# Receptance from z2 by split weights, scores of four row groups interleaved, gates late, on eight Trainium2 cores

## The chip, the cores and the metric

The kernel runs on the 8 cores of one Trainium2 chip. Cores 2b and 2b+1 work on batch element b of four: both compute all 256 tokens up to z2, and each the second half of the work for its own 128 tokens only. There is no exchange between cores. Time is device microseconds of the slowest core. Each core has TensorE (PE), VectorE (DVE), ScalarE (ACT), GpSimd (POOL) and SyncE (SP), each with its own instruction queue, in order; they are tied together by semaphores.

## What is computed

Two layers on x of 4 x 256 tokens x 256 channels. Cut to what matters:

```
x = x + attn0(wkv(x, f, f, w, u, cond))            # 16 heads, softmax
x = x + ffn0(wkv(x, f, f, w2, u2, cond))           # router: 2 of 8 experts, then w3
x = x + attn1(wkv(x, f, f, w3, u3, cond))          # 32 heads of 8, linear attention
x = x + fp8_matmul(wkv(x, f, f, w4, u4, cond))

wkv:   num, den = scans forward and backward over the tokens; sigmoid(r) * num / den * gain
attn1: xx = shift(z) - z; xr = z + xx * maa_r; r = xr @ Wr.T      (k, v, g likewise)
       y  = (r k.T * decay mask) v + r state * decay;  out = (groupnorm(y) * silu(g)) @ Wo.T
ffn0:  logits -> softmax -> top 2 -> w1, b1, w2, b2 of the chosen; gelu; weighted sum; @ w3.T
```

## The kernel before

It is written by hand, engine by engine: each of the blocks `sync`, `gpsimd`, `scalar`, `tensor` and `vector` is a list in the order in which its engine runs it. Channels lie on the partitions in two halves (index `k`, `kb` or `o`; NB = 2), tokens along the free axis. PSUM has eight banks `bk(0)` to `bk(7)`, and `pair(i)` is two of them.

**The head.** SP and ACT issue the loads at once. `small` (decays, gains and such) comes first on ACT's queue, then the identity, then `offset`, one integer: the first token of the core's own half. VectorE waits for `small`, then makes the four scans of layer 0's denominator and numerator. TensorE meanwhile runs `keep_warm(13)` (L571: products of a zero tile into a bank nobody reads) and then sums the denominator's scans with identity products (L580 to L587); `den_max` (L949) reads these sums, two halves, three products each. After them come the reciprocal and `z0`, on which the first attention hangs.

**First attention to z1.** Scores of four row groups (32 partitions each) are interleaved (L564), row maxima are taken (L998, L1006) and turned back into q (`max_into_q`, L1013). `wvm`, a mean of the v weights for later, stands in between (L1037, L1038). Then come exponentials, weighted values, normalisation (`rden`, `znrm`), the quotient of the next layer (L1051), sigmoid and `z1` (L1075). GpSimd has parts of the wkv sums; after `own_tokens` it multiplies layer 2's denominator by its reciprocal (L368) and clears `vm` (L372).

**Router.** TensorE multiplies z1 with the switch weights (L726), VectorE adds up the rows (L1082, L1084), TensorE sums over partitions (L733); VectorE adds the bias (`logit`, L1086), takes the two largest and their indices, and gathers each chosen expert's weights by comparing indices with `iota`, multiplying and adding over the experts (L1096, L1100), in two parts. `bd1` and `bd2` are block-diagonal matrices of them; TensorE uses them in L743 and L748, with a gelu on ScalarE between. L754 is the last part of w3, from which sigmoid and `z2` (`zpad`, L1154) come.

**Second attention.** VectorE makes the difference of shifted and plain z2 for the own tokens, then twelve mixes (`mix`, L1149, 128x128 each): two of `mixr`, two of `mixk`, four of `mixv`, two more of `mixk`, and after `rm` and `rdec` two of `mixg`. TensorE stays warm with `keep_warm(11, 4)` and then makes r1 of `mixr`, k1, v, then scores. `rm` is r1 masked to one head of four at a time (L1176). `rwkv_scores(n)` makes a quarter of the scores: half `kb`, row groups `2 rp` and `2 rp + 1`, eight products. VectorE multiplies each quarter with the decay mask (`decay_scores`, L1199, 128x1024) and puts layer 3's scans, `kdec`, `state` and the gate terms (L1220) between. `rwkv_out(kb)` (L827, L834) makes y of one half from the state and the masked scores. GpSimd starts its part of layer 3 (L376 to L381) when `rm`'s first half is there.

**Tail.** ScalarE squares y, TensorE averages (`variance`, L843), ScalarE takes logarithm, exponential and square, VectorE scales (`yn`), TensorE applies Wo (L865), a table load and the last sigmoid follow on ScalarE, then the fp8 steps on VectorE, one product and the output. `x2`'s own half is picked by two 0/1 matrices `pick` (L853).

## Time and profile before

| | us |
|---|---|
| median of 3 runs | 88.03 (87.8 to 88.11) |
| the profiled execution | 88.17 |
| its span, slowest core (core 0) | 86.1 (cores: 85.5 to 86.1) |
| PE busy | 72.2 (84%) |
| DVE busy | 73.0 (85%) |
| ACT busy | 48.7 (57%) |
| POOL busy | 23.5 (27%) |

The span runs from the first to the last instruction of the core; 2.1 us of the profiled execution lie around it. All times below are from the span's start. A PE group "x8" of float32 products is four products, as each leaves two records. A duration contains the drain; back to back, the next starts earlier. "idle before" and the engine and tile behind the arrow say what ended a wait.

### The profile page before, as it was taken

The page shows a single profiled execution, that of the slowest core. Times are in us where ns is not written, and L with a number is a line of the kernel's source. Part 1 is how long each engine was busy: PE and PEld are TensorE (multiplying, and loading weights), DVE is VectorE, ACT ScalarE, POOL GpSimd, SP SyncE. Part 2 cuts the span into 40 slices and gives each one's busy share as a digit, 9 for nine tenths or more (in the row PEclk, how much of TensorE's full clock was granted, in tenths as well). Part 3 has the DMA queues.
Part 4 walks back from the last instruction along what each step waited for, and adds up shares of the span by engine and source line. Part 5 has one row for each costly group of instructions (what it writes and reads, how often), then busy time and mean ns, then how long its engine had stood idle before and what let it go on. Part 6 is the DMA issues. An engine that isn't in the chain of part 4 may idle for free.

```text
span 85.8 us, 1642 instructions; the slowest of 8 cores (85.5 to 86.1 us)
## 1 busy us (share of the span) xinstructions
PE 72.0 (84%) x602; PEld 49.1 (57%) x602; DVE 73.0 (85%) x180; ACT 48.8 (57%) x113; POOL 23.5 (27%) x32
## 2 busy tenths in 40 slices
PE   4965976899999695998998999899999999977210
PEld 2312634684754362566684587674877979866110
DVE  0089999999959999999899689897999999985790
ACT  0555176599999969799596009956013093418300
POOL 7100000000799999700550000000039101920000
PEclk9999999999999999999999999999999999999985
DMA  0659899998980000099998000000000000000001
GB/s 7 181 115 174 218 293 342 315 328 297 303 332 19 0 0 0 8 141 221 206 218 183 15 0 0 0 0 0 0 0 0 8 0 4 0 0 0 0 0 61
DMA packets 2457, 8.56 MB, mean 100 GB/s; under 512 B 402, under 2 KB 1298, under 8 KB 1938
## 3 DMA queue, kind: packets, MB, share of 16 engines
q1 hardware_dynamic: 1872, 6.23, 24.8%
q0 software_dynamic: 288, 2.10, 12.7%
q10 hardware_dynamic: 290, 0.14, 0.6%
q8 instruction: 4, 0.07, 0.3%
q14 instruction: 3, 0.02, 0.1%
HBM read 8.33 MB, written 0.13 MB: 99 GB/s over the span
## 4 chain that ended last, share of the span: by engine, by line
PE 50%; DVE 32%; ACT 7%; DMA 4%; issue 3%; DVEq 1%
PE bank L564 5%; PE bank L797 5%; DMA small<-in_small 4%; PE bank L605 4%; PE bank L558 4%; PE bank L766 4%; PE bank L834 3%; PE bank L773 3%; DVE fwd_even L906 3%; ACT L403 3%; PE bank L571 3%; DVE bwd_even L904 3%; DVE row_max L1006 3%; DVE row_max L998 3%; PE bank L748 2%
## 5 line engine op out<-in xcount | busy, mean ns | idle before, releaser
L409 ACT ACTIVATE wmask<-consts,numbers 128x128 f32<-128x128 f32 x32 | 9.9, 395 | 0.8 <-DVE numbers L977 0.8
L403 ACT ACT_TABLE_LOAD x6 | 7.7, 1283 | 2.4 <-issue 2.3
L571 PE MATMUL bank<-still 128*128 128x512 bf16 x24 | 7.1, 460 | 1.1 <-POOL still L314 1.1
L326 POOL TENSOR_TENSOR eu<-eu,fk 128x512 f32<-128x512 f32 x2 | 2.5, 1272 | 19.6 <-DVE bwd_odd L904 19.6
L558 PE MATMUL bank<-consts_bf 128*128 128x512 bf16 x24 | 6.7, 381 | 1.4 <-DVE q_heads L1013 1.4
L459 ACT ACTIVATE probs<-bank 128x1024 f32<-128x1024 f32 x6 | 5.8, 1023 | 1.4 <-PE bank L564 1.3
L376 POOL TENSOR_TENSOR eu<-eu,fown 128x256 f32<-128x256 f32 x1 | 0.7, 729 | 19.5 <-DVE rest L1176 19.5
L906 DVE TENSOR_TENSOR_SCAN fwd_even<-numbers,seq 128x256 f32<-128x256 f32 x8 | 5.8, 745 | 0.0
L571 PEld LDWEIGHTS bank<-still 128*128 128x128 bf16 x24 | 2.7, 115 | 4.8 <-issue 2.2
L904 DVE TENSOR_TENSOR_SCAN bwd_even<-seq,numbers 128x255 f32<-128x255 f32 x8 | 5.2, 665 | 0.0
L906 DVE TENSOR_TENSOR_SCAN fwd_odd<-numbers,seq 128x256 f32<-128x256 f32 (+1 forms) x8 | 5.2, 675 | 0.0
L904 DVE TENSOR_TENSOR_SCAN bwd_odd<-seq,numbers 128x255 f32<-128x255 f32 (+1 forms) x8 | 5.1, 668 | 0.0
L558 PEld LDWEIGHTS bank<-consts_bf 128*128 128x128 bf16 x24 | 2.2, 97 | 4.7 <-DVE q_heads L1013 2.3
L1199 DVE TENSOR_TENSOR probs<-bank,wmask 128x1024 f32<-128x1024 f32 x4 | 4.8, 1208 | 0.0
L998 DVE TENSOR_REDUCE row_max<-bank 128x4 f32<-128x1024 f32 x4 | 4.8, 1210 | 0.0
L797 PE MATMUL bank<-rest,q_heads 32*128 32x128 f32 x64 | 4.6, 283 | 0.0
L797 PEld LDWEIGHTS bank<-rest,q_heads 32*128 32x128 f32 x64 | 3.9, 186 | 1.0 <-issue 0.7
L605 PE MATMUL bank<-z,weights 128*128 128x256 f32 x16 | 3.9, 386 | 0.2 <-DVE z L971 0.2
L921 DVE TENSOR_SCALAR numbers<-small 128x8 f32<-128x8 f32 x1 | 0.2, 170 | 4.3 <-DMA small<-in_small 4.3
L605 PEld LDWEIGHTS bank<-z,weights 128*128 128x128 f32 x16 | 2.9, 189 | 1.1 <-DVE z L971 0.6
L564 PE MATMUL bank<-k_heads,q_heads 32*128 32x256 f32 (+1 forms) x64 | 3.5, 341 | 0.0
L564 PE MATMUL bank<-q_heads,k_heads 32*128 32x256 f32 (+1 forms) x64 | 3.5, 341 | 0.0
(232 smaller groups left out, 185.2 us busy)
## 6 DMA issues: line engine op xcount, KB each, us to landing
switch<-in_switch SPq DMA_DIRECT2D x1, 2048.0 KB, 15.5
wmask<-in_own POOLq DMA_DIRECT2D x2, 1024.0 KB, 12.0
weights<-in_weights SPq DMA_DIRECT2D x1, 1280.0 KB, 18.3
weights<-in_weights SPq DMA_DIRECT2D x1, 768.0 KB, 7.4
weights<-in_weights SPq DMA_DIRECT2D x1, 512.0 KB, 9.3
consts<-in_consts SPq DMA_DIRECT2D x1, 345.0 KB, 8.5
fk<-in_fside SPq DMA_DIRECT2D x1, 256.0 KB, 3.4
x<-in_x SPq DMA_DIRECT2D x1, 256.0 KB, 3.2
```

Of the source, the lines that this page charges most:

```text
L403: A.add_instruction(mybir.InstLoadActFuncSet(name=nc.get_next_instruction_name(), act_func_set_id=which))
L409: A.activation(wmask[:, h], const("negd"), ACT.Exp, scale=lam[:, h:h + 1]).then_inc(s["wmask"], 1)
L459: A.activation(probs[:, 2 * u + rp], pair(base + 2 * rp)[:].rearrange("p (b n) -> p b n", b=2), ACT.Exp, scale=D0 ** -0.5).then_inc(s["pro ...
L558: mm(four(base + g, n), identb, mask[kind].unsqueeze(1).to_broadcast([P, 512 // n, n]), start=True, stop=False)
L564: last = mm(four(base + g, n)[:, b], left(rows, e, c), right(rows, e, c), start=False, stop=(b == len(blocks) - 1), tile_position=(32 * g, 0))
L571: mm(bk(at), still[:, 0:P], still[:], start=True, stop=True)
L605: last = mm(bk(at)[:, 0:T], mat(name + "0")[:, k, o * P:(o + 1) * P], z0[:, k], start=(k == 0), stop=(k == NB - 1))
L797: last = mm(pair((4, 0)[n % 2])[:, 512 * rr + e * P:512 * rr + (e + 1) * P], kown[rows, kb], rm[rows, kb, e], start=True, stop=True, tile_ ...
L904: return V.tensor_tensor_scan(b, seq[:, m, k, 1:T][:, ::-1], decay.to_broadcast([P, T - 1]), 0.0, ALU.add, ALU.mult)
L906: return V.tensor_tensor_scan(f, decay.to_broadcast([P, T]), seq[:, m, k], 0.0, ALU.mult, ALU.add)
L998: V.reduce_max(wide_max(kb, rp), pair(base + 2 * rp)[:].rearrange("p (g e t) -> p g e t", g=2, e=2), axis=X).then_inc(s["max_done"], 1)
L1199: V.tensor_tensor(masked[:, n].rearrange("p r n -> p (r n)"), pair((4, 0)[n % 2])[:], wmask[:, h:h + 8].rearrange("p h t -> p (h t)"), ALU ...
```

## The change

Receptance: Wr is split by ScalarE into Wr scaled by 1 - maa_r (in place) and `wr_back`, scaled by maa_r. r1 is then the first on z2 plus the second on z2 shifted by one token, eight products instead of four, and `mixr` goes. TensorE reads z2 and x2 at the core's own offset, for which it loads `offset` into a register, ahead of `keep_warm(13)`; the warmers before r1 are 2 instead of 11. Router: the expert weights lie as one row per expert and input; one comparison makes a 0/1-masked copy `hot`, and a product with the 0/1 matrix `place` spreads it over the partitions. `pick` goes: x2 is added with the identity. `wvm`'s scaling is folded into `wvc`. Layer 1's quotient is split in halves, the first ahead of the normalisation; GpSimd's product of layer 2 moves behind its clearing of `vm` and waits for `lg_full`, the switch product; one scan of layer 3 moves ahead of the logits; the cast of w8 moves ahead of the router. Second attention: `mixk` and `mixv` of the own tokens come first, `rm` and `rdec` follow as soon as r1 is there, the other mixes after them; scores are made by half, 16 products over four row groups; `rwkv_out` is split; the gate terms and the `iscale` operations come late.

On TensorE at the very start, before:

```order
L548 UNCONDITIONAL_BRANCH
L571 MATMUL bank<-still 128x512 x13
L580 MATMUL bank<-fwd_even,consts 128x256
L584 MATMUL bank<-bwd_even,consts 128x256
L587 MATMUL bank<-eu,consts 128x256
```

and now:

```order
L557 UNCONDITIONAL_BRANCH
L583 TENSOR_LOAD offset
L583 ISA x2
L580 MATMUL bank<-still 128x512 x13
L591 MATMUL bank<-fwd_even,consts 128x256
L595 MATMUL bank<-bwd_even,consts 128x256
L598 MATMUL bank<-eu,consts 128x256
L591 MATMUL bank<-fwd_even,consts 128x256
```

The register load stands ahead of the warmers (`still`), and the warmers ahead of the sums of `fwd_even`, `bwd_even` and `eu`.

On TensorE in the second attention (`zaug` holds mixk and mixv, `rest` is rm, the first `q_heads` is kown), before:

```order
L571 MATMUL bank<-still 128x512 x11
L766 MATMUL bank<-probs,weights 128x128 x4
L766 MATMUL bank<-zaug,weights 128x128 x4
L773 MATMUL bank<-wvc,zaug 128x256 x4
L797 MATMUL bank<-rest,q_heads 128x128 x8
L773 MATMUL bank<-weights,zaug 128x256 x2
L797 MATMUL bank<-rest,q_heads 128x128 x8
L766 MATMUL bank<-probs,weights 128x128 x4
L817 MATMUL bank<-den,znrm 128x128 x2
```

and now, from the last of the eight products of r1:

```order
L798 MATMUL bank<-k_heads,wr_back 128x128
L783 MATMUL bank<-zaug,weights 128x128 x4
L789 MATMUL bank<-wvc,zaug 128x256 x2
L815 MATMUL bank<-rest,q_heads 128x128 x16
L789 MATMUL bank<-weights,zaug 128x256 x2
L789 MATMUL bank<-wvc,zaug 128x256 x2
L783 MATMUL bank<-probs,weights 128x128 x4
L836 MATMUL bank<-den,znrm 128x128 x2
L815 MATMUL bank<-rest,q_heads 128x128 x16
```

Scores come 16 at a time, twice, instead of 8 at a time, four times; v is split in two, and only its own half is ahead of the scores.

On VectorE between z2's difference and the first masked scores (`rest` is rm, the first `q_heads` is rdec, `zaug` mixk and mixv, `probs` at L1149 mixr and mixg), before:

```order
L1161 TENSOR_TENSOR probs<-k_heads 128x2x128
L1149 SCALAR_TENSOR_TENSOR zaug<-probs,small,k_heads 128x128 x8
L1176 TENSOR_TENSOR rest<-bank,small 128x512 x2
L1179 TENSOR_TENSOR q_heads<-bank,wp 128x256
L1149 SCALAR_TENSOR_TENSOR probs<-probs,small,k_heads 128x128 x2
L1187 CAST numbers<-iscale_bf 128x1
L1188 TENSOR_SCALAR numbers<-numbers,small 128x1
L1189 RECIPROCAL numbers<-numbers 128x1
L1190 TENSOR_SCALAR numbers<-numbers 128x1
L1199 TENSOR_TENSOR probs<-bank,wmask 128x1024
```

and now:

```order
L1182 TENSOR_TENSOR probs<-k_heads 128x2x128
L1160 SCALAR_TENSOR_TENSOR zaug<-probs,small,k_heads 128x128 x2
L1187 TENSOR_TENSOR rest<-bank,small 128x512 x2
L1190 TENSOR_TENSOR q_heads<-bank,wp 128x256
L1160 SCALAR_TENSOR_TENSOR zaug<-probs,small,k_heads 128x128 x4
L1160 SCALAR_TENSOR_TENSOR probs<-probs,small,k_heads 128x128 x2
L1205 TENSOR_TENSOR probs<-bank,wmask 128x1024
```

Six of the eight mixes now stand behind `rm`; the four `iscale` operations (L1187 to L1190 in the numbering of before) have left.

The diff, cut to its core:

```diff
             own_tokens(1)
             pool.wait_ge(s["eukv"], 3)
-            pool.wait_ge(s["rec"], 2)
-            G.tensor_tensor(eu[:, 2, 1], fwds[0][:, 1], rec[:, 2], ALU.mult).then_inc(s["rec_used"], 1)
             pool.wait_ge(s["st_full"], len(ST_UNITS))
             G.memset(zpad[:, :, 0:1], 0.0).then_inc(s["zpad_padded"], 1)
             pool.wait_ge(s["av_full"], len(GROUPS))
+            pool.wait_ge(s["t_full"], NB)
             G.memset(vm[:].rearrange("p g e c -> p (g e c)"), 0.0).then_inc(s["vm_cleared"], 1)
+            pool.wait_ge(s["rec"], 2)
+            pool.wait_ge(s["lg_full"], 1)
+            G.tensor_tensor(eu[:, 2, 1], fwds[0][:, 1], rec[:, 2], ALU.mult).then_inc(s["rec_used"], 1)
             pool.wait_ge(s["rm"], 1)
...
+            link(A.activation(keep_r, col(MAA_COL["r"], NB), ACT.Copy, scale=-1.0, bias=1.0))
+            for k in range(NB):
+                link(A.activation(wr_back[:, k], mat("r1")[:, k], ACT.Identity, scale=col(MAA_COL["r"] + k), bias=0.0))
+                A.activation(mat("r1")[:, k], mat("r1")[:, k], ACT.Identity, scale=keep_r[:, k:k + 1],
+                             bias=0.0).then_inc(s["wr"], 1)
...
+            pe.wait_ge(s["in_offset"], 16)
+            own = pe.value_load(offset[0:1, 0:1], min_val=0, max_val=OWN)
             pe.wait_ge(s["still"], 1)
             keep_warm(13)
...
+                if o == 0:
+                    pe.wait_ge(s["in_expert"], 16)
+                    pe.wait_ge(s["hot"], 1)
+                    pe.wait_ge(s["in_consts"], 16)
+                    mm(bk(1)[:, 64:64 + TOPK * EB], const("place"), hot[:].rearrange("p k c -> p (k c)"), start=True,
+                       stop=True).then_inc(s["chosen_full"], 1)
...
-            keep_warm(11, 4)
-            pe.wait_ge(s["mixr"], NB)
-            channels(0, "r1", lambda k: mixr[:, k]).then_inc(s["r1_full"], 1)
+            keep_warm(2, 4)
+            for k in range(NB):
+                pe.wait_ge(s["wr"], k + 1)
+                pe.wait_ge(s["z2"], k + 1)
+                for o in range(NB):
+                    for n, w in enumerate((mat("r1"), wr_back)):
+                        last = mm(bk(o)[:, 0:OWN], w[:, k, o * P:(o + 1) * P], zpad[:, k, bass.ds(own + 1 - n, OWN)],
+                                  start=(k == 0 and n == 0), stop=(k == NB - 1 and n == 1))
+            last.then_inc(s["r1_full"], 1)
...
+            def rwkv_scores(kb):
+                pe.wait_ge(s["rm"], kb + 1)
+                if kb == 0:
+                    pe.wait_ge(s["kown"], 1)
+                    pe.wait_ge(s["gel"], 4)
+                    pe.wait_ge(s["rdec"], 1)
                 else:
-                    pe.wait_ge(s["kown"], 1)
-                    pe.wait_ge(s["rm"], 2)
-                    if n == 0:
-                        pe.wait_ge(s["gel"], 4)
-                    else:
-                        pe.wait_ge(s["rdec"], 1)
+                    pe.wait_ge(s["masked"], 2)
                 for e in range(GH):
-                    for rr in range(2):
-                        rows = slice(32 * (2 * rp + rr), 32 * (2 * rp + rr) + 32)
-                        last = mm(pair((4, 0)[n % 2])[:, 512 * rr + e * P:512 * rr + (e + 1) * P], kown[rows, kb],
-                                  rm[rows, kb, e], start=True, stop=True,
-                                  tile_position=(32 * (2 * rp + rr), 0))
-                last.then_inc(s["score_full"], 1)
+                    for g in range(RG):
+                        rows = slice(32 * g, 32 * g + 32)
+                        last = mm(pair((4, 0)[g // 2])[:, 512 * (g % 2) + e * P:512 * (g % 2) + (e + 1) * P],
+                                  kown[rows, kb], rm[rows, kb, e], start=True, stop=True, tile_position=(32 * g, 0))
+                        if e == GH - 1 and g % 2 == 1:
+                            last.then_inc(s["score_full"], 1)
...
+            tokens(2, wvc[:], mixv, 1).then_inc(s["v1_full"], 1)
             rwkv_scores(0)
             pe.wait_ge(s["mixk"], 2)
-            tokens(3, mat("k1"), mixk, [0]).then_inc(s["kT_full"], 1)
-            rwkv_scores(1)
+            tokens(6, mat("k1"), mixk, 0).then_inc(s["kT_full"], 1)
+            pe.wait_ge(s["mixv"], 2)
+            tokens(3, wvc[:], mixv, 0).then_inc(s["v1_full"], 1)
             pe.wait_ge(s["mixg"], 1)
...
+            def from_tokens(kb, groups):
+                pe.wait_ge(s["masked"], 2 * kb + groups[-1] // 2 + 1)
+                for e in range(GH):
+                    for g in groups:
+                        last = mm(bk(3 - kb)[32 * g:32 * g + 32, 0:OWN], vm[:, 4 * kb + g, e],
+                                  masked[:, 2 * kb + g // 2, g % 2, e * P:(e + 1) * P],
+                                  start=False, stop=(e == GH - 1), tile_position=(0, 32 * g))
+                return last
...
+            from_state(0)
+            from_tokens(0, range(RG)).then_inc(s["y_full"], 1)
+            mm(bk(OUT_BANK[0])[:, 0:OWN], ident, x2[:, 0, bass.ds(own, OWN)], start=True, stop=False)
+            from_state(1)
+            from_tokens(1, (0, 1))
             variance(0)
-            pe.wait_ge(s["pick"], 2)
+            from_tokens(1, (2, 3)).then_inc(s["y_full"], 1)
+            variance(1)
             pe.wait_ge(s["gate_terms"], 1)
-            for o in range(NB):
-                for n in range(2):
-                    mm(bk(OUT_BANK[o])[:, 0:OWN], pick[:, n], x2[:, o, n * OWN:(n + 1) * OWN], start=(n == 0),
-                       stop=False)
-            rwkv_out(1)
-            variance(1)
+            mm(bk(OUT_BANK[1])[:, 0:OWN], ident, x2[:, 1, bass.ds(own, OWN)], start=True, stop=False)
...
-            link(V.reduce_sum(wvm[:], mat("v1").rearrange("p k (h c) -> p (k h) c", c=D1), axis=X))
-            wvm_ready = step(V.tensor_scalar(wvm[:], wvm[:], 1.0 / D1, None, ALU.mult))
+            wvm_ready = step(V.reduce_sum(wvm[:], mat("v1").rearrange("p k (h c) -> p (k h) c", c=D1), axis=X))
...
+            quotient(1, 0)
...
-            quotient(1)
+            quotient(1, 1)
...
+            dve.wait_ge(s["w16"], 1)
+            link(V.tensor_scalar(w16[:].bitcast(U16), w16[:].bitcast(U16), 0x017F, 7, ALU.bitwise_and,
+                                 ALU.logical_shift_left))
+            V.tensor_scalar(wbf[:].rearrange("p k o -> p (k o)"), w16[:].bitcast(F16), 256.0, None,
+                            ALU.mult).then_inc(s["wbf"], 1)
             dve.wait_ge(s["lg_full"], 1)
             dve.wait_ge(s["in_consts"], 16)
             link(V.tensor_tensor(lmask[:], bk(0)[:, 0:T].rearrange("p (e t) -> p e t", e=E), outer(const("diagm"), E),
                                  ALU.mult))
             V.reduce_sum(lgr[:], lmask[:], axis=X).then_inc(s["lgr"], 1)
+            scan(3, 0, False, 0)
...
             link(V.max(top[:], logit[:]))
+            V.tensor_scalar(below[:], top[:], top[:, 0:1], None, ALU.subtract).then_inc(s["below"], 1)
             link(V.max_index(topi[:], top[:], logit[:]))
             link(V.tensor_copy(topf[:], topi[:]))
...
+            V.scalar_tensor_tensor(hot[:], inner(topf[:, 0:TOPK], EB), const("iota"), outer(expert[:], TOPK),
+                                   ALU.is_equal, ALU.mult).then_inc(s["hot"], 1)
+            num2 = num_times(1)
+
+            dve.wait_ge(s["chosen_full"], 1)
...
-                z2 = step(V.scalar_tensor_tensor(zpad[:, k, 1:T + 1], sig[:, 2, k], gain, ratio[:, 2, k], ALU.mult,
-                                                 ALU.mult))
-            after(z2)
+                V.scalar_tensor_tensor(zpad[:, k, 1:T + 1], sig[:, 2, k], gain, ratio[:, 2, k], ALU.mult,
+                                       ALU.mult).then_inc(s["z2"], 1)
+            dve.wait_ge(s["z2"], NB)
             link(V.tensor_tensor(diff[:, :, OWN:T], zpad[:, :, bass.ds(own, OWN)], zpad[:, :, bass.ds(own + 1, OWN)],
                                  ALU.subtract))
...
+            mix_own(mixk[:, :, OWN:T], "k").then_inc(s["mixk"], 1)
             front = step(V.tensor_tensor(diff[:, :, 0:OWN], zpad[:, :, 0:OWN], zpad[:, :, 1:OWN + 1], ALU.subtract))
...
+            mix_own(mixv[:, :, OWN:T], "v").then_inc(s["mixv"], 1)
 
             dve.wait_ge(s["r1_full"], 1)
             for k in range(NB):
-                V.tensor_tensor(rm[:, k], outer(bk(0)[:, k * OWN:(k + 1) * OWN], GH), inner(col(QUAD_COL, GH), OWN),
+                V.tensor_tensor(rm[:, k], outer(bk(k)[:, 0:OWN], GH), inner(col(QUAD_COL, GH), OWN),
                                 ALU.mult).then_inc(s["rm"], 1)
             dve.wait_ge(s["decay_rows"], 1)
-            V.tensor_tensor(flat(rdec[:]), bk(0)[:, 0:M], wp[:].rearrange("p k t -> p (k t)"),
+            V.tensor_tensor(rdec[:], pair(0)[:].rearrange("p (k n) -> p k n", k=NB)[:, :, 0:OWN], wp[:],
                             ALU.mult).then_inc(s["rdec"], 1)
-            for k in range(NB):
-                last = mix(mixg[:, k], "g", zpad[:, k, bass.ds(own + 1, OWN)], diff[:, k, OWN:T], k)
-            last.then_inc(s["mixg"], 1)
-
-
-            dve.wait_ge(s["in_iscale"], 16)
-            link(V.tensor_copy(iscale, iscale_bf[:]))
-            V.tensor_scalar(oscale, iscale, col(WS_COL), None, ALU.mult)
-            link(V.reciprocal(rscale, iscale))
-            link(V.tensor_scalar(rscale, rscale, gain, None, ALU.mult))
+            after(front)
+            mix_front(mixk, "k").then_inc(s["mixk"], 1)
+            mix_front(mixv, "v").then_inc(s["mixv"], 1)
+            mix_own(mixg, "g").then_inc(s["mixg"], 1)
+
 
             def decay_scores(n):
                 dve.wait_ge(s["score_full"], n + 1)
@@ -1202,25 +1208,23 @@
             decay_scores(0)
             dve.wait_ge(s["kT_full"], 1)
             V.tensor_tensor(kdec[:].rearrange("p (h c) -> p h c", c=D1),
-                            bk(3)[:, 0:C].rearrange("p (h c) -> p h c", c=D1), inner(dk[:], D1),
+                            bk(6)[:, 0:C].rearrange("p (h c) -> p h c", c=D1), inner(dk[:], D1),
                             ALU.mult).then_inc(s["kdec"], 1)
-
-            scan(3, 0, False, 0)
             decay_scores(1)
             scan(3, 0, False, 1)
+            scan(3, 0, True, 0)
             dve.wait_ge(s["state_full"], 1)
             V.scalar_tensor_tensor(state[:], bk(2)[:, 0:C].rearrange("p (k c) -> p k c", k=NB), second,
                                    outer(const("smask"), NB), ALU.mult, ALU.mult).then_inc(s["state"], 1)
-            scan(3, 0, True, 0)
+            scan(3, 0, True, 1).then_inc(s["scan_done"], 1)
             decay_scores(2)
-            scan(3, 0, True, 1).then_inc(s["scan_done"], 1)
+            decay_scores(3)
             dve.wait_ge(s["sig_g"], 1)
             for k in range(NB):
                 for dst, by in ((gbeta, col(BETA_COL + k)), (ggamma, gam2[:, k:k + 1])):
                     last = V.scalar_tensor_tensor(dst[:, k], sgate[:, k], by, bk(7)[:, k * OWN:(k + 1) * OWN],
                                                   ALU.mult, ALU.mult)
             last.then_inc(s["gate_terms"], 1)
```

## Rows read from the trace of the kernel before

**Rows 1.** The chain of waits, core 0: start us, us, what

```profile
0.72 3.80 DMA small<-in_small
...
11.93 0.31 DVE den L949
```

**Rows 2.** PE timeline, core 0: start us, us, engine, line, op, out<-in, count [idle before]

```profile
1.09 5.16 PE L571 MATMUL bank<-still 128*128 128x512 bf16 x13 [1.09 <-POOL still L314]
...
10.45 0.59 PE L582 MATMUL bank<-eu,consts 128*128 128x256 f32 x2
...
10.88 0.59 PE L584 MATMUL bank<-bwd_even,consts 128*128 128x256 f32 x2
```

**Rows 3.** The same view on cores 3 and 4

```profile
1.09 5.73 PE L571 MATMUL bank<-still 128*128 128x512 bf16 x13 [1.09 <-POOL still L314]
...
1.09 4.30 PE L571 MATMUL bank<-still 128*128 128x512 bf16 x13 [1.09 <-POOL still L314]
```

**Rows 4.** ACT queue's timeline, core 0

```profile
1.64 0.54 ACTq L418 DMA_DIRECT2D offset<-in_offset  x1
```

**Rows 5.** Line 1026 on DVE, the register load: ns min/median/max, first and last start us

```profile
L1026 DVEq TENSOR_LOAD <-offset x1: 556/556/556, 22.1 to 22.1; - x1
...
L1026 DVEq FUSED_REGOPS  x1: 228/228/228, 22.7 to 22.7; - x1
```

**Rows 6.** DVE timeline, core 0, first attention

```profile
31.84 1.28 DVE L1038 TENSOR_SCALAR wvm<-wvm 128x64 f32<-128x64 f32 x1
...
33.64 1.78 DVE L906 TENSOR_TENSOR_SCAN fwd_even<-numbers,seq 128x256 f32<-128x256 f32 x2
...
35.35 1.24 DVE L904 TENSOR_TENSOR_SCAN bwd_even<-seq,numbers 128x255 f32<-128x255 f32 x2
```

**Rows 7.** POOL timeline, core 0

```profile
33.03 1.26 POOL L326 TENSOR_TENSOR eu<-eu,fk 128x512 f32<-128x512 f32 x1
...
63.76 0.72 POOL L376 TENSOR_TENSOR eu<-eu,fown 128x256 f32<-128x256 f32 x1 [19.51 <-DVE rest L1176]
...
66.25 0.85 POOL L381 TENSOR_SCALAR eu<-eu 128x256 f32<-128x256 f32 x1
```

**Rows 8.** PE timeline, core 0, first attention to y

```profile
36.14 1.17 PE L564 MATMUL bank<-q_heads,k_heads 32*128 32x128 f32 x32
...
46.37 1.93 PE L726 MATMUL bank<-switch,z 128*32 128x256 f32 x32 [0.30 <-DVE z L1075]
...
54.53 1.99 PE L748 MATMUL bank<-probs,bd 128*128 128x256 f32 x8 [0.22 <-DVE bd L1128]
...
60.70 1.16 PE L766 MATMUL bank<-probs,weights 128*128 128x128 f32 x8
...
64.53 1.16 PE L797 MATMUL bank<-rest,q_heads 32*128 32x128 f32 x16
...
75.17 1.54 PE L834 MATMUL bank<-probs,vaug 128*32 128x128 f32 x32
```

**Rows 9.** DVE timeline, core 0, router to tail

```profile
49.74 0.17 DVE L1086 TENSOR_TENSOR logit<-bank,small 128x8 f32<-128x8 f32 x1 [0.48 <-PE bank L733]
...
50.62 0.63 DVE L1096 SCALAR_TENSOR_TENSOR esel<-consts,topf,expert 128x136 f32<-128x136 f32 x2
...
58.51 0.88 DVE L1154 SCALAR_TENSOR_TENSOR k_heads<-sig,numbers,ratio 128x256 f32<-128x256 f32 x2 [0.41 <-ACT sig L518]
...
60.90 2.18 DVE L1149 SCALAR_TENSOR_TENSOR zaug<-probs,small,k_heads 128x128 f32<-128x128 f32 x8
...
66.18 1.22 DVE L1199 TENSOR_TENSOR probs<-bank,wmask 128x1024 f32<-128x1024 f32 x1
...
73.66 1.22 DVE L1199 TENSOR_TENSOR probs<-bank,wmask 128x1024 f32<-128x1024 f32 x1
...
80.35 0.62 DVE L1249 SCALAR_TENSOR_TENSOR zT<-sig,numbers 128x128 f32<-128x128 f32 x2 [0.64 <-ACT sig L546]
```

**Rows 10.** Line 1149 on DVE, four mixes: ns min/median/max, first and last start us

```profile
L1149 DVE SCALAR_TENSOR_TENSOR probs<-probs,small,k_heads x4: 342/349/725, 60.0 to 64.8; 128x128 f32<-128x128 f32 x4
```

148 lines of the change are left out of this document (55 added, 93 removed).

## The prediction

> **What bounds the kernel now.** I read the busy shares first (the table above): TensorE 84% and VectorE 85% of 86.1 us. Neither is the bound throughout, so I went on to the chain of waits and to the two engines' timelines, stage by stage. Four places matter.
> The head: the chain starts with the landing of `small` at 4.52 and then lies on VectorE; `den_max(1)` at 11.93 is one of its steps, and what follows up to z0 stands behind it on VectorE [rows 1]. TensorE is early there: it starts its 13 warming matmuls at 1.09, and the sixth sum that `den_max(1)` needs runs from 10.88 to 11.47 [rows 2].
> The router: TensorE has 0.30 us idle before the switch product at 46.37 and 0.22 before the expert product at 54.53; VectorE waits 0.48 before the logits at 49.74 [rows 8, 9].
> The second attention: z2 starts at 58.51, and VectorE is then busy without a gap until the last of four masked-score products, 73.66 to 74.88 [rows 9]. TensorE fills its time too, but eleven of its matmuls there are warmers. The last group of `rwkv_out` starts 0.3 us after that product ends, and ends at 76.71 [rows 8].
> The tail from there is a chain of short steps over TensorE, ScalarE (a table load, then the last sigmoid) and VectorE, which waits 0.64 for that sigmoid [rows 9].
>
> **The change, part by part.** Times are of the profiled execution (88.17 us, its span 86.1; 88.17 is 0.14 over the median of 88.03), and "before" times stand for the place.
>
> *1. TensorE reads the offset before it warms up: +1.7 us.* In the changed kernel TensorE's first rows are a wait for the offset's DMA, a register load and then the 13 warmers, and the six sums for `den_max(1)` stand behind those. Nothing of this is in the trace of before on TensorE, so I bound it. The offset is issued at 1.64 behind `small` and the identity matrix on ScalarE's queue [rows 4]; `small`, issued at 0.72, landed 3.80 later at 4.52 [rows 1]. The offset lands between that and its own issue plus 3.80, 5.4; being four bytes, nearer to the first: I take 4.7. VectorE's load of the same register took 556 ns from 22.1 on, and 228 ns of register work followed at 22.7 [rows 5], so 0.85 to 0.95 in all. So the warmers start at about 4.7 + 0.95 = 5.65 in place of 1.09.
> On core 0 thirteen of them took 5.16 us, of which the last 0.16 is the drain of the last; on core 3 5.73, on core 4 4.30 [rows 2, 3]. The granted clock is given as 1.00 all along, but the spacing tells the level: core 3 holds 0.43 us per matmul of 512 columns, the 1.2 GHz level, all the way; the others end at half of that. I take 5.0 us: the sums start at 10.65. Six matmuls of 256 float32 columns are spaced 0.43 and the last takes 0.59 [rows 2]: 10.65 + 5 x 0.43 + 0.59 + 0.06 = 13.45 against 11.93, 1.5 us late. Core 3's value gives 2.1, core 4's 0.7. The time is that of the slowest core and eight cores draw from this spread, so I take 1.7. VectorE goes on from there without a gap to z0 and every later stage hangs on z0, so nothing gives it back; what hid the warmers before was the wait for `small`, and that cover is gone. Bounds: 0.6 (core 4's warm-up, offset at 4.6) and 2.8 (core 3's, offset at 5.4).
>
> *2. The maximum of q, head 1: 0.* The scaling of `wvm` goes: 64 elements that took 1.28 us [rows 6]. It was short work that waited for GpSimd. Behind it `max_into_q(1)` waits for a transposition anyway, so TensorE and ScalarE get less than its 1.28. But VectorE's next instructions are four scans, which stood behind GpSimd's product of 33.03 to 34.29 already (two scans in 1.78 us where two others took 1.24) [rows 6, 7]; they would now meet the same GpSimd work sooner and end where they ended. VectorE reaches the normalisation at most 0.1 us earlier. I take 0, bounds -0.6 (the scans go first) and +0.1.
>
> *3. z1: -0.35.* The quotient is halved and GpSimd's 512-element product leaves this stretch, so VectorE is ready when the sigmoid is. TensorE's idle 0.30 before the switch product is what that can give [rows 8]; 0.05 more from the start of the normalisation.
>
> *4. Router: +0.1.* The gather with two masks and a reduction becomes one 0/1 row, a small matmul with `place`, and a copy. VectorE's part gets shorter by two selections at least (0.63 [rows 9]). Two things take it back. One scan (0.6) now stands ahead of the logits in an idle stretch of 0.48 [rows 9], and GpSimd's product is let go by `lg_full`, so it runs (1.25 us) over that stretch; the scan would end 0.45 after the logits are there. And TensorE now holds the second half of the w3 part and all `bd1` products behind the small matmul, which waits for the 0/1 row: the selections began 0.88 after the logits [rows 9], and with `below` ahead and one selection to run that is 1.2. In sum TensorE starts the `bd1` products 0.6 later; they take 4 x 0.43 = 1.72, and the expert product, which had waited 0.22 for `bd2` [rows 8], now waits for nothing on VectorE and starts 0.1 later. Bounds: -0.3 (the scan isn't held) and +0.4.
>
> *5. Second attention: -2.5.* (a) Receptance no longer waits for a mixed input: TensorE starts at z2's first half, about 59.0. Eight products at 0.256 each (four products, as eight records, in 1.03 and a drain [rows 8]) give 2.05: r1 is full at 61.3, where VectorE has done the difference, both own mixes (0.27 each, eight in 2.18 [rows 9]) and is free at 61.45. (b) The `rm` products, which before stood behind the eight mixes that end at 63.0, start at 61.45 and end, with `rdec`, at 63.0. (c) Six mixes, the two mixr fewer, follow: 1.65 us of work. But GpSimd is released by the first `rm`: its four instructions, each of which reads SBUF, ran from 63.76 to 67.10 [rows 7] and now run from 62.1 to about 65.5, right over the mixes. In the trace one mix met one of them: 725 ns against 342 [rows 10], 0.38 lost. Three meetings at 0.38 are 1.15; if the mix waits each time until a GpSimd instruction is through (0.85 each [rows 7], less their gap, the first one half through), 1.9. I take 1.5, so the mixes end at 66.15. (d) The four small operations on `iscale`, the 0.67 us between the last mix's end (64.8 and 0.725 [rows 10]) and the first masked product (66.18 [rows 9]), are gone from here. The first masked product starts at 66.15, as before. (e) From there VectorE had 8.6 us to the end of the fourth, 66.18 to 74.8. One scan (0.6) was moved ahead and the gate terms behind (four of a mix's size, some 0.26 each): 7.0, so masked 4 is at 73.15 against 74.8. (f) TensorE: the scores of one half, 16 products, took 2 x 1.16, each eight over two row groups; 16 of the same size over four row groups took 1.17 in the first attention [rows 8]. So both halves of the scores cost 2.3 and not 4.6, and TensorE follows VectorE: only the last eight products stand behind masked 4 (0.75 and the drain), and y is full at 73.25 + 0.85 = 74.1, with variance(0) ahead of them on the same engine 0.1 later at most. Before: 76.71. Gain 2.5. The gate terms, now late, run 73.15 to 74.2, beside these products and the squares.
>
> *6. Tail: +0.3.* ScalarE has variance(0)'s three steps still in hand when y's second half is there (0.2). The four `iscale` operations (0.67) now lie between the last yn and the last ratio, where VectorE had the 0.64 us idle [rows 9]: 0.1. Casting w8 moved to an idle stretch near 47.5, nothing. ScalarE's four weight scalings lie in its idle five us before the router's sigmoid, and are done 9 us before r1 needs them.
>
> Sum: 1.7 + 0 - 0.35 + 0.1 - 2.5 + 0.3 = -0.75. From 88.17 that is 87.4, on the median's scale 87.3.
>
> One rule weighed against 5 (c): the row shows one mix held for 0.38 us beside a GpSimd instruction [rows 10]. The Trainium skill (SBUF — State Buffer, "SBUF: two separate sides") says that VectorE with two SBUF inputs and a GpSimd instruction that reads SBUF exclude each other for the whole instruction. By that rule three meetings cost 1.9 and the sum would come to 87.7; by the row alone, 1.15, to 86.95. The trace agrees in kind; its one meeting began when the GpSimd instruction was partly through, so it can't tell the size.
>
> **The rivals.** *A, the start costs more than the attention gives (slower).* Place: the six sums behind the warmers. Core 3's 13 warmers were at 1.2 GHz to the end [rows 3]. If on one of eight cores the rise comes later still, say after three of the six sums, these cost 0.86 each: 5.65 + 5.55 + 3 x 0.86 + 2 x 0.43 + 0.59 + 0.06 = 15.3, 3.4 late, and the sum is +0.9: 88.95. It decides from a delay of 2.45 us on, `den_max(1)` after 14.4. For it: slowest of eight, and a register load on TensorE that no row shows. Against: cores 0 and 4 rose within 5 us of starting [rows 2, 3].
> *B, cheap collisions (faster).* GpSimd's chain doesn't hold the mixes (it yields, or runs between them): masked 4 at 71.7, and TensorE, which then has its own products end to end, fills y at 72.8: 1.3 more. Or the start costs 0.6 only: 1.1 more. Either gives about 86.1, both 84.9. For it: GpSimd's four are chained, with gaps in which VectorE may get through. Against: the one collision [rows 10], the 1.28 us and the 1.78 us [rows 6], all on the same pair of engines.
> *C, no difference.* Masked 4 comes 1.2 us later than I say because the mixes lose a full 1.9 and the router another 0.4, or the dynamic reads of z2 on TensorE cost 0.1 to 0.2 each before each of eight products; then r1, `rm` and all behind are 1 us late: 88.1 to 88.3.
> *D, the interleaving doesn't do what it says*, 16 products over four row groups take 2.3 us: the second half's scores end at 71.2, when VectorE comes for them at 71.0; price 0.2 to 0.3, since VectorE is the bound. It changes the sum to 87.6 and is part of the forecast's range.
>
> **How the numbers follow.** Forecast with D 0.45 (own range 86.6 to 88.0), A 0.18, B 0.20, C 0.17. The likeliest is 87.3. For 8 in 10 the range takes in B's single cases and A's milder ones: 85.7 to 88.9. What a measurement can tell is 0.3%, 0.26 us. Faster by that (below 87.77): 0.45 x 0.93 + 0.20 = 0.62, and 0.02 of C, 0.64. Within: 0.03 + 0.09 = 0.12. Slower (above 88.29): A 0.18 and 0.06 of C, 0.24.
>
> **What would show it.** Right: warmers that start at 5.6 to 5.8; `den_max(1)` at 13.3 to 14; z0 1.5 to 2 late; then, counted from z2, r1 full 2.8 us on and `rm` started at once; mixes behind `rdec` that read 0.7 us in three places while GpSimd's four instructions run; first masked product 7.6 us after z2's start and the fourth ended 14.6 after it, against 16.3; 16 scores in 1.2. Wrong: warmers that start before 5; no mix over 0.5; VectorE idle before `rm` or before the third masked product, which would make TensorE the bound there; a half-speed sum of 0.86 on any core. If z2 comes later than 60.0, part 1 or 4 is larger than said.

## The result, and the profile after

The changed kernel takes 87.28 us (median of 6 runs, 87.08 to 87.71) beside 87.94 for the kernel before on the same chip: ratio 0.9922, 95% interval 0.9894 to 0.995. It is faster, by 0.66 us or 0.8%; 87.3 was forecast. In a later comparison it took 87.35 us. Its profiled execution took 87.71 us with a longest span of 85.9 (core 7), so 1.8 lie around it.

The profile after, core 7. First the chain of waits at the start and around it:

```profile
1.64 3.02 DMA offset<-in_offset
4.66 0.88 issue
5.54 5.55 PE bank L580 x13
```

The offset lands at 4.66, the register load takes 0.88, and the 13 warmers run from 5.54 to 11.09; they now belong to the chain. `den_max(1)` in VectorE's timeline of the kernel before, core 0 (the chain's view in [rows 1] has it at 11.93):

```profile
11.85 0.40 DVE L949 SCALAR_TENSOR_TENSOR den<-bank,sig 128x256 f32<-128x256 f32 x1
```

In the timeline after (same columns as [rows 9]) `den_max(1)` and the stages that follow:

```profile
13.72 0.42 DVE L965 SCALAR_TENSOR_TENSOR den<-bank,sig 128x256 f32<-128x256 f32 x1 [0.20 <-PE bank L595]
...
34.73 2.43 DVE L922 TENSOR_TENSOR_SCAN fwd_even<-numbers,seq 128x256 f32<-128x256 f32 x2
37.09 1.24 DVE L920 TENSOR_TENSOR_SCAN bwd_even<-seq,numbers 128x255 f32<-128x255 f32 x2
...
50.51 1.14 DVE L922 TENSOR_TENSOR_SCAN fwd_odd<-numbers,seq 128x256 f32 x1
51.57 0.13 DVE L1110 TENSOR_TENSOR logit<-bank,small 128x8 f32<-128x8 f32 x1
...
60.15 0.88 DVE L1165 SCALAR_TENSOR_TENSOR k_heads<-sig,numbers,ratio 128x256 f32<-128x256 f32 x2 [0.36 <-ACT sig L526]
...
63.06 1.28 DVE L1187 TENSOR_TENSOR rest<-bank,small 128x512 f32<-128x512 f32 x2
...
64.59 2.27 DVE L1160 SCALAR_TENSOR_TENSOR zaug<-probs,small,k_heads 128x128 f32<-128x128 f32 x4
...
67.31 1.21 DVE L1205 TENSOR_TENSOR probs<-bank,wmask 128x1024 f32<-128x1024 f32 x1
...
72.05 2.33 DVE L1205 TENSOR_TENSOR probs<-bank,wmask 128x1024 f32<-128x1024 f32 x2
```

`den_max(1)` starts at 13.72 against 11.85, 1.87 late; z0 is 1.90 late (17.96 against 16.06), z2 at 60.15 against 58.51 [rows 9]: 1.64 late. From z2 on time is won: `rm` starts 2.91 after it, the first masked product 7.16 and the fourth ends at 74.38 (the last row holds the third and the fourth), 14.23 after it (before 16.37). TensorE behind it (timeline):

```profile
62.55 0.39 PE L798 MATMUL bank<-k_heads,wr_back 128*128 x2
...
70.13 1.17 PE L815 MATMUL bank<-rest,q_heads 32*128 32x128 f32 x32 [0.51 <-DVE probs L1205]
71.59 0.49 PE L844 MATMUL bank<-q_heads 128*128 128x128 f32 x2 [0.29 <-DVE q_heads L1217]
72.01 1.08 PE L851 MATMUL bank<-probs,vaug 128*32 128x128 f32 x32
...
73.66 1.07 PE L851 MATMUL bank<-probs,vaug 128*32 128x128 f32 x16
74.66 0.49 PE L860 MATMUL bank<-eu,consts 128*128 128x128 f32 x2
75.08 1.07 PE L851 MATMUL bank<-probs,vaug 128*32 128x128 f32 x16
```

The first row is the last of r1's eight products. From the state product at 71.59 to y's end at 76.15 TensorE has no gap: 4.56 us of its own work stand between VectorE's `state` (L1217) and y. That is 16.0 after z2, against 18.2 before (76.71 [rows 8] less 58.51).

Step by step, in the profiled executions (core 0 before, core 7 after):

| | forecast | measured | how |
|---|---|---|---|
| 1 start | +1.7 | +1.9 | den_max(1) 11.85, 13.72; z0 +1.90 |
| 2 maximum of q | 0 | -0.2 | z0 +1.90, normalisation +1.68 |
| 3 z1 | -0.35 | -0.34 | switch product 46.37, 47.71 |
| 4 router | +0.1 | +0.3 | z2 +1.64, switch product +1.34 |
| 5 second attention | -2.5 | -2.2 | y less z2: 18.2, 16.0 |
| 6 tail | +0.3 | +0.36 | span's end less y: 9.39, 9.75 |

These add up to -0.2, what the two spans show (86.1, 85.9). The profiled execution of after is at the long end of its kind: `den_max(1)` starts between 11.98 and 13.72 on its eight cores, as the 13 warmers start between 4.86 and 5.58 there and take 4.28 to 5.67 us, and core 7 drew the latest. Over all runs the median of the longest span is 86.0 before and 85.45 after.

One thing is needed to read the times below. The time of a run is its longest core span and what lies around it. For the kernel before, the changed one and most others this is 1.8 us in most runs; in most runs of three of the experiments (the late GpSimd chain, the three edits, the scores by half) it is 2.4 to 2.9. Nothing in a core's trace shows that part. So I give the median of the longest span beside each time, and read mechanisms from spans and traces. Ratios and spans in the table are of fast runs alone (no die at a lower clock, within 1.5% of the kernel's fastest run), the microseconds are of all runs, which matters for the kernel of all edits only: its four fast runs out of six have a median of 83.96, not 84.52.

### The profile page after: what moved, and what is told of

It is laid out like the page before. It is cut to its first block, busy times and chain, and to the rows that moved or that the text cites. A ratio compares the mean times of both kernels' runs of the same rounds, so it can differ in the third digit from the quotient of the medians.

```text
span 85.9 us, 1650 instructions; the slowest of 8 cores (84.2 to 85.9 us)
## 1 busy us (share of the span) xinstructions
PE 68.7 (80%) x599; PEld 47.7 (56%) x599; DVE 71.2 (83%) x176; ACT 50.3 (58%) x116; POOL 24.1 (28%) x32
## 4 chain that ended last, share of the span: by engine, by line
PE 43%; DVE 37%; issue 6%; ACT 5%; DMA 4%; ACTq 1%; DVEq 1%
PE bank L580 6%; DVE fwd_even L922 5%; PE bank L573 4%; PE bank L616 4%; DVE zaug L1160 4%; DMA offset<-in_offset 4%; DVE bwd_even L920 3%; DVE row_max L1022 3%; PE bank L567 3%; PE bank L851 2%; PE bank L737 2%; PE bank L688 2%; PE bank L749 2%; PE bank L765 2%; PE bank L760 2%
## 5 line engine op out<-in xcount | busy, mean ns | idle before, releaser
L580 PE MATMUL bank<-still 128*128 128x512 bf16 x15 | 6.1, 586 | 5.5 <-DMA offset<-in_offset 5.5
L580 PEld LDWEIGHTS bank<-still 128*128 128x128 bf16 x15 | 2.0, 139 | 8.7 <-issue 8.6
L922 DVE TENSOR_TENSOR_SCAN fwd_even<-numbers,seq 128x256 f32<-128x256 f32 x8 | 6.4, 824 | 0.0
L1160 DVE SCALAR_TENSOR_TENSOR zaug<-probs,small,k_heads 128x128 f32<-128x128 f32 x8 | 3.5, 490 | 0.0
L440 ACT ACTIVATE rec<-den 128x256 f32<-128x256 f32 x2 | 0.8, 416 | 4.2 <-DVE den L965 4.2
```

The costliest lines, as they stand in the source:

```text
L580: mm(bk(at), still[:, 0:P], still[:], start=True, stop=True)
L922: return V.tensor_tensor_scan(f, decay.to_broadcast([P, T]), seq[:, m, k], 0.0, ALU.mult, ALU.add)
L1160: return V.scalar_tensor_tensor(dst, dz, col(MAA_COL[name] + k), z, ALU.mult, ALU.add)
```

## The experiments

| kernel | us | ratio to before | 95% | longest span |
|---|---|---|---|---|
| changed kernel | 87.28 | 0.9922 | 0.9894 to 0.995 | 85.45 |
| the same again | 87.35 | 0.9893 | 0.984 to 0.9945 | 85.5 |
| warmers first | 85.46 | 0.9723 | 0.9683 to 0.9763 | 83.65 |
| six warmers | 85.84 | 0.9747 | 0.97 to 0.9794 | 84.05 |
| before, offset first | 89.81 | 1.0207 | 1.0162 to 1.0252 | 87.8 |
| wvm scaling back | 87.64 | 0.995 | 0.9928 to 0.9973 | 85.75 |
| product set free | 86.94 | 0.9881 | 0.9841 to 0.9921 | 85.15 |
| GpSimd chain late | 86.82 | 0.9865 | 0.9823 to 0.9907 | 84.3 |
| scores by half | 88.31 | 1.0008 | 0.9972 to 1.0045 | 85.85 |
| mixr back | 87.89 | 0.9944 | 0.9909 to 0.9979 | 86.1 |
| tail | 87.15 | 0.9901 | 0.988 to 0.9922 | 85.3 |
| three edits | 85.11 | 0.9625 | 0.9567 to 0.9683 | 82.3 |
| all edits | 84.52 | 0.9577 | 0.9528 to 0.9625 | 81.9 |

### The start: three runs

Warmers first, in the changed kernel:

```
-            pe.wait_ge(s["in_offset"], 16)
-            own = pe.value_load(offset[0:1, 0:1], min_val=0, max_val=OWN)
             pe.wait_ge(s["still"], 1)
             keep_warm(13)
+            pe.wait_ge(s["in_offset"], 16)
+            own = pe.value_load(offset[0:1, 0:1], min_val=0, max_val=OWN)
```

> The changed kernel with one thing undone: TensorE runs its 13 warmers first and reads the offset behind them. Theory (step 1 of the prediction stands, and the loss at the start comes down undiminished): den_max(1) goes from 13.7 back to about 12.1, z0 from 18.0 to about 16.2, z2 from 60.15 to 58.4, and the time is 1.7 to 1.9 us below the changed kernel, 85.4 to 85.6, or 0.971 to 0.974 of the kernel before. The register load (0.9) then lies at 6.3 to 7.2, ahead of the sums of 10.9, where TensorE waits anyway. Rival (part of the loss is hidden at the router or in the tail, as GpSimd and the table loads give slack): less than 1.2 us is had back, 86.1 or more. Second rival (the register load behind the warmers lets the clock fall, so the sums run at the 1.2 GHz level, 0.86 us apart): den_max(1) at 14 or later, and no gain.

Measured 85.46 us, 1.82 below the changed kernel. PE's and DVE's timelines of this kernel, core 2:

```profile
1.09 4.67 PE L580 MATMUL bank<-still 128*128 128x512 bf16 x13 [1.09 <-POOL still L316]
```

```profile
11.57 0.40 DVE L965 SCALAR_TENSOR_TENSOR den<-bank,sig 128x256 f32<-128x256 f32 x1
```

TensorE is through with the warmers at 5.8 and `den_max(1)` starts with no wait at all. The other side, the kernel before with nothing but the read put in ahead of the warmers:

```
+            pe.wait_ge(s["in_offset"], 16)
+            own = pe.value_load(offset[0:1, 0:1], min_val=0, max_val=OWN)
             pe.wait_ge(s["still"], 1)
             keep_warm(13)
```

> The kernel before, with one thing of the change added: TensorE waits for the offset and loads the register ahead of its 13 warmers. Nothing else is touched and the register isn't used. Theory: it alone costs the 1.79 us by which den_max(1) came later in the changed kernel, so 89.7 to 89.9 us, 1.020 to 1.022 of before, and the rest of the change is then worth 2.4 to 2.6. Rival (the late den_max has another part in it, the other instruction order of the changed kernel): 1.0 us or less, and den_max(1) before 13.0.

Measured 89.81 us, 1.92 above the 87.89 of the kernel before; `den_max(1)` starts at 13.72, as in the changed kernel:

```profile
13.72 0.42 DVE L951 SCALAR_TENSOR_TENSOR den<-bank,sig 128x256 f32<-128x256 f32 x1 [0.20 <-PE bank L586]
```

So the read's place costs 1.8 to 1.9 in both kernels, undiminished at the end, and the rest of the change is worth 2.4 to 2.5 (85.46 against 87.89, 87.28 against 89.81). Is it the read, or the 13 warmers behind it?

```
-            keep_warm(13)
+            keep_warm(6)
```

> The changed kernel with 6 warmers in place of 13, still behind the offset. They run from 5.55 to about 8.1 at the 1.2 GHz level; the third of the six sums waits for ScalarE until 8.8 whatever stands ahead. Theory (step 1: what costs is the place of the warmers, ahead of the sums in TensorE's queue; the clock comes up during them): the last three sums run 0.43 apart, or 0.86 if the clock hasn't risen, den_max(1) starts at 11.2 to 12.6 in place of 13.7, VectorE's own scans set the lower end, and the time is 85.6 to 86.3 us, 0.973 to 0.981 of before. Rival (the warmers' number is needed: the clock stays at the 1.2 GHz level through the sums and the projections of z0 behind them): den_max(1) at 12.6, z0's projections 0.86 apart, and 87.3 or more.

Measured 85.84 us. PE's timeline, core 1:

```profile
5.15 2.73 PE L580 MATMUL bank<-still 128*128 128x512 bf16 x6 [5.15 <-DMA offset<-in_offset]
7.68 1.06 PE L591 MATMUL bank<-fwd_even,consts 128*128 128x256 f32 x2
...
10.24 1.03 PE L591 MATMUL bank<-fwd_even,consts 128*128 128x256 f32 x2
11.10 0.61 PE L593 MATMUL bank<-eu,consts 128*128 128x256 f32 x2
```

Four sums run 0.85 apart, which is the 1.2 GHz level; behind them, from 11.1 on, they run 0.43 apart, the 2.4 GHz level, without the seven warmers that are gone. (The granted clock reads 1.00 in both stretches; it is the spacing that tells.) `den_max(1)` starts at 12.17 here, the latest of the eight cores; the others, with one to three slow sums, have it from 11.33 on, and on six cores it doesn't wait for TensorE at all. So what costs is the wait for the offset together with the warmers queued behind it: 7 of the 13 warmers are 1.4 us, though sums at half speed are the price of leaving them out.

### The maximum of q: the scaling back

```
-            wvm_ready = step(V.reduce_sum(wvm[:], ...))
+            link(V.reduce_sum(wvm[:], ...))
+            wvm_ready = step(V.tensor_scalar(wvm[:], wvm[:], 1.0 / D1, None, ALU.mult))
...
-  ... inner(wvm[:], D1), -1.0 / D1,
+  ... inner(wvm[:], D1), -1.0,
```

> The changed kernel with the scaling of wvm back where it was (64 elements, on VectorE ahead of the second product of q's maximum; in the kernel before it took 1.28 us, as GpSimd held it). By step 2 of the prediction: no difference, 87.3 us, since the next scans meet the same GpSimd product. By the two traces (z0 came 1.90 late and the normalisation 1.68): 0.2 slower, 87.5. Rival (the 1.28 us were all on the path): 1.2 slower, 88.5.

Measured 87.64 us, 0.3 slower. DVE's timeline, core 5:

```profile
31.72 1.22 DVE L1014 TENSOR_REDUCE row_max<-bank 128x4 f32<-128x1024 f32 x1
...
35.36 1.79 DVE L922 TENSOR_TENSOR_SCAN fwd_even<-numbers,seq 128x256 f32<-128x256 f32 x2
37.07 1.24 DVE L920 TENSOR_TENSOR_SCAN bwd_even<-seq,numbers 128x255 f32<-128x255 f32 x2
```

With the scaling (1.28) the two forward scans take 1.79; without it they take 2.43. From `row_max` to the backward scans it is 5.35 us with it and 5.19 without (31.90 to 37.09): of 1.28 us removed, 0.16 arrive there. In the time, and in the longest span, it is 0.3. GpSimd's products hold the scaling where it stands there, and the scans where it doesn't.

### The router: GpSimd's product free of the switch product

```
             pool.wait_ge(s["rec"], 2)
-            pool.wait_ge(s["lg_full"], 1)
             G.tensor_tensor(eu[:, 2, 1], fwds[0][:, 1], rec[:, 2], ALU.mult).then_inc(s["rec_used"], 1)
```

> The changed kernel, with GpSimd's product of layer 2 no longer waiting for the switch product: it runs right behind the clearing of vm, near 44, where VectorE is in the quotient. Theory (step 4: the scan ahead of the logits was held 0.5 us by that product, and TensorE waited 0.51 for what followed): the scan takes 0.6 in place of 1.14, the logits start with their sum, and 0.3 to 0.5 us are had at z2: 86.8 to 87.0 us, 0.987 to 0.990 of before. Rival (the product now meets the normalisation and holds znrm or the quotient instead, as in the kernel before, where the step to z1 was 0.35 longer): what the router gains z1 loses, 87.2 to 87.4, within 0.3% of the changed kernel.

Measured 86.94 us, 0.34 below the changed kernel; longest span 0.3 below. DVE's timeline, core 4:

```profile
44.34 1.11 DVE L1065 SCALAR_TENSOR_TENSOR ratio<-eu 128x256 f32<-128x256 f32 x1
...
50.50 0.68 DVE L921 TENSOR_TENSOR_SCAN fwd_odd<-numbers,seq 128x256 f32 x1
51.10 0.14 DVE L1109 TENSOR_TENSOR logit<-bank,small 128x8 f32<-128x8 f32 x1
```

The product now meets the quotient (1.11 in place of 0.42), in a stretch where VectorE had 0.63 us idle ahead of z1: z1 stands where it stood, the scan takes 0.68 in place of 1.14, the logits come 0.47 sooner, z2 0.46 sooner. One and the same GpSimd product costs 0.3 to 0.5 (span, trace) in one place and nothing in the other.

### Second attention: GpSimd's chain behind the mixes

```
-            pool.wait_ge(s["rm"], 1)
+            pool.wait_ge(s["mixg"], 1)
```

> The changed kernel, with GpSimd's chain of layer 3 (four instructions, 0.72 to 0.85 us each) let go by the last mix and no longer by the first rm product, so that no mix meets one of them. Theory (step 5 c: the mixes lose 1.07 to GpSimd): the six mixes take 1.7 us in place of 2.9 and the first masked product starts 1.0 us sooner, at 66.3. The end gains less, since TensorE was what the last two masked products' y waited for: 0.3 to 0.6, so 86.7 to 87.0 us, 0.986 to 0.989 of the kernel before. Rival 1 (VectorE was the bound to the end): 1.0, 86.3. Rival 2 (GpSimd's chain, 1.9 us later, now meets the decay scores, or TensorE or VectorE waits for its results): nothing gained, or up to 0.8 lost, 87.3 to 88.1; a masked product then reads more than 1.25 us, or one of the late sums has a wait for POOL ahead of it.

Measured 86.82 us; the longest span fell by 1.15, more than I expected, and the part around it was 2.5 in place of 1.8. DVE's timeline, core 7:

```profile
59.59 0.88 DVE L1165 SCALAR_TENSOR_TENSOR k_heads<-sig,numbers,ratio 128x256 f32<-128x256 f32 x2 [0.36 <-ACT sig L526]
...
64.02 1.13 DVE L1160 SCALAR_TENSOR_TENSOR zaug<-probs,small,k_heads 128x128 f32<-128x128 f32 x4
...
65.59 1.22 DVE L1205 TENSOR_TENSOR probs<-bank,wmask 128x1024 f32<-128x1024 f32 x1
...
68.19 0.85 DVE L922 TENSOR_TENSOR_SCAN fwd_odd<-numbers,seq 128x256 f32 x1
```

GpSimd's chain, its first and last instruction, and TensorE's last products of y, same core:

```profile
65.76 0.73 POOL L380 TENSOR_TENSOR eu<-eu,fown 128x256 f32<-128x256 f32 x1 [15.24 <-DVE probs L1160]
...
68.10 0.85 POOL L385 TENSOR_SCALAR eu<-eu 128x256 f32<-128x256 f32 x1
```

```profile
73.54 1.07 PE L851 MATMUL bank<-probs,vaug 128*32 128x128 f32 x16
```

The four mixes take 1.13 in place of 2.27. The first three instructions of GpSimd's chain now meet the first two masked products, which read PSUM and SBUF, and hold neither (1.22); its last instruction, from 68.10 on, costs a scan 0.17 (0.85 in place of 0.68). y is full 15.0 after z2 in place of 16.0: the whole 1.0 arrives. I had expected TensorE to give back half of it; that the time lies in my 86.7 to 87.0 all the same is luck, as the part around the span grew by 0.7. But TensorE's gapless stretch begins behind `state`, which VectorE makes; what VectorE gains ahead of `state`, y gains. (`state` itself starts 9.95 after z2 in place of 10.93.)

### Second attention: the order of the scores

```
-                for e in range(GH):
-                    for g in range(RG):
+                for rp, e, rr in [(rp, e, rr) for rp in range(2) for e in range(GH) for rr in range(2)]:
+                        g = 2 * rp + rr
```

> The changed kernel with the 16 score products of a half in the old order: first the eight of row groups 0 and 1, then the eight of 2 and 3. Nothing else is touched. Theory from the trace of the changed kernel (TensorE is what y waits for from the second half of the scores on): each half takes 2.3 us in place of 1.17; the first half costs the 1.1 less TensorE's 0.5 idle ahead of the second, the second costs 1.15, and y is full 1.7 to 2.0 us later: 88.9 to 89.3, 1.011 to 1.016 of before. Rival 1, as the prediction priced it (VectorE is the bound, so slower scores cost 0.2 to 0.3): 87.5, 0.995. Rival 2 (the interleaving does nothing for 32-row products): the 16 products take 1.17 in either order, 87.3.

Measured 88.31 us, but the longest span rose by 0.4 only, and 2.7 lie around it. PE's timeline, core 2:

```profile
64.33 1.72 PE L815 MATMUL bank<-rest,q_heads 32*128 32x128 f32 x32
...
69.64 1.72 PE L815 MATMUL bank<-rest,q_heads 32*128 32x128 f32 x32 [0.33 <-DVE probs L1205]
```

Sixteen products over two row groups take 1.72, not the 2.3 that both my prediction and this expectation said: I had counted the drain at the end of the 1.16 [rows 8] for each eight. Back to back an eight costs 0.86, and interleaving four groups saves 0.55 per half. The first 0.55 goes into TensorE's idle time, as the second half of the scores starts 9.97 after z2 here and 9.98 there. Of the second some 0.35 do: the state product follows the start of these scores by 1.65 in place of 1.46, and y is full 16.2 after z2 in place of 16.0. The prediction's price for this rival, 0.2 to 0.3, came out, but for a slowdown half as large as it had assumed; mine of 1.7 to 2.0 here is wrong.

### Second attention: receptance of mixed inputs

```
+            for k in range(NB):
+                mix(mixr[:, k], "r", zpad[:, k, bass.ds(own + 1, OWN)], diff[:, k, OWN:T], k).then_inc(s["wr"], 1)
             mix_own(mixk[:, :, OWN:T], "k").then_inc(s["mixk"], 1)
...
                 for o in range(NB):
-                    for n, w in enumerate((mat("r1"), wr_back)):
-                        last = mm(bk(o)[:, 0:OWN], w[:, k, o * P:(o + 1) * P], zpad[:, k, bass.ds(own + 1 - n, OWN)],
-                                  start=(k == 0 and n == 0), stop=(k == NB - 1 and n == 1))
+                    last = mm(bk(o)[:, 0:OWN], mat("r1")[:, k, o * P:(o + 1) * P], mixr[:, k],
+                              start=(k == 0), stop=(k == NB - 1))
```

> The changed kernel with receptance as in the kernel before, of mixed inputs: VectorE makes the two mixr mixes right behind the difference, TensorE takes four products in place of eight, ScalarE's weight scalings go; every other part of the new order stays. Theory (what the split weights save is VectorE's two mixes, the rest of the gain is in the order): r1 is full at about 63.1 in place of 62.9, VectorE comes to rm 0.5 us later, and the time is 0.4 to 0.6 above the changed kernel, 87.7 to 87.9, 0.997 to 0.999 of before. Rival 1 (the receptance by split weights carries most of the second attention's gain, as r1 no longer waits for VectorE): 1.2 us or more, 88.5 and above. Rival 2 (it carries nothing, since TensorE bounds the later part): 87.3.

Measured 87.89 us, 0.54 above the changed kernel beside it. DVE's and PE's timelines, core 3:

```profile
59.70 0.88 DVE L1158 SCALAR_TENSOR_TENSOR k_heads<-sig,numbers,ratio 128x256 f32<-128x256 f32 x2 [0.35 <-ACT sig L521]
...
63.13 1.28 DVE L1182 TENSOR_TENSOR rest<-bank,small 128x512 f32<-128x512 f32 x2
```

```profile
61.62 1.16 PE L791 MATMUL bank<-mixr,weights 128*128 128x128 f32 x8 [1.71 <-DVE mixr L1153]
```

r1 is full 3.1 after z2 (61.62 + 1.16 less 59.70) against 2.8 with split weights. What is saved is VectorE's two mixes: `rm` starts 3.43 after z2 in place of 2.91. So the split weights are worth 0.5 of the second attention's 2.2, and all the rest, the new order and the interleaved scores, the other 1.7. Of that the interleaving is 0.2 by the run before this one; the remaining 1.5 (shorter stretches on VectorE, the moved scan, gate terms and `iscale` operations) is read from the traces and was not taken apart by runs.

### The tail

```
             pe.wait_ge(s["wbf"], 1)
+            keep_warm(9, 4)
             for k in range(NB):
                 pe.wait_ge(s["qbf"], k + 1)
...
                 link(V.tensor_tensor(yn[:, k], bk(3 - k)[:, 0:OWN], ggamma[:, k], ALU.mult))
+                if k == 1:
+                    dve.wait_ge(s["in_iscale"], 16)
+                    link(V.tensor_copy(iscale, iscale_bf[:]))
+                    V.tensor_scalar(oscale, iscale, col(WS_COL), None, ALU.mult)
+                    link(V.reciprocal(rscale, iscale))
+                    link(V.tensor_scalar(rscale, rscale, gain, None, ALU.mult))
                 dve.wait_ge(s["rstd"], k + 1)
```

(The same lines go from behind the loop.)

> The changed kernel with two edits in the tail: the four small iscale operations go back into VectorE's idle 0.83 us ahead of the second rstd product, and nine warming matmuls stand ahead of the last product, where TensorE is idle for 2.9 us. Theory (step 6: the iscale operations held the first fp8 step by what the trace shows, 0.82 from the table load's end to it in place of 0.59; and the last product ran at 0.58 in place of 0.40 since the granted clock fell in the idle stretch): 0.15 to 0.25 from the first, 0.15 to 0.2 from the second, 86.9 to 87.0 us, the longest span 0.3 to 0.4 below 85.5. Rival 1 (the iscale operations run in the shadow of the sigmoid, the clock costs nothing on the slowest core): no change, 87.3. Rival 2 (nine warmers at half clock take 3.9 us and hold the last product): 88.2 or more.

Measured 87.15 us. From y's end to the span's end it is 9.35 in the profiled execution, against 9.75 in the changed kernel and 9.39 before. DVE's and PE's timelines, core 3:

```profile
79.59 0.61 DVE L1254 SCALAR_TENSOR_TENSOR zT<-sig,numbers 128x128 f32<-128x128 f32 x2 [0.64 <-ACT sig L555]
```

```profile
79.22 2.11 PE L580 MATMUL bank<-still 128*128 128x512 bf16 x9
81.95 0.49 PE L891 MATMUL bank<-qbf,wbf 128*128 128x128 bf16 x4 [0.63 <-DVE qbf L1271]
```

From the start of the last table load (77.98) to the first fp8 step it is 1.61 us in place of 1.83 (78.18 to 80.01), and VectorE waits 0.64 again, as in [rows 9]. The last product takes 0.49 in place of 0.58:

```profile
82.46 0.58 PE L890 MATMUL bank<-qbf,wbf 128*128 128x128 bf16 x4 [2.89 <-DVE qbf L1269]
```

(the changed kernel, core 7). Over the runs the longest span fell by 0.15 only, half of what I expected.

### Three edits, and all of them

The first is `r0`, the changed kernel itself as a baseline beside these.

> The changed kernel itself, as a common baseline for the three runs beside it on the same chip. 87.28 us, 0.992 of the kernel before, within 0.3%.

Warmers first, the product set free and the chain late, together:

> The changed kernel with three edits at once: warmers ahead of the offset, GpSimd's product of layer 2 no longer waiting for the switch product, and GpSimd's chain of layer 3 let go by the last mix. Theory (each repairs a different stage, and VectorE bounds all three stages): their single gains of 1.8, 0.35 and 0.45 us add up to 2.6, so 84.7, 0.963 of before; if the second attention gives in full the 1.0 that its masked products gain, 84.2, 0.958. Rival (the gains overlap, since GpSimd's product now meets something else when the start is earlier): 85.0 or more.

The longest span is 82.3: 3.15 less than the changed kernel's, against 1.8 + 0.3 + 1.15 = 3.25 for the three alone. They add up. The time, 85.11, is above my 84.2 to 84.7 and in the range of the rival (85.0 or more, the gains overlap), as 2.7 lie around the span; the spans speak against that rival. With the tail edits and one more,

```
+            mm(bk(OUT_BANK[0])[:, 0:OWN], ident, x2[:, 0, bass.ds(own, OWN)], start=True, stop=False)
             from_state(0)
             from_tokens(0, range(RG)).then_inc(s["y_full"], 1)
-            mm(bk(OUT_BANK[0])[:, 0:OWN], ident, x2[:, 0, bass.ds(own, OWN)], start=True, stop=False)
```

> The kernel of the three edits (warmers ahead of the offset, GpSimd's product free of the switch product, its chain behind the mixes) with both tail edits and one more: the first identity product of x2 stands ahead of the state product, where TensorE waits 0.26 us, and no longer behind y's first half. Theory (behind the scores TensorE is what y waits for, so 0.3 us less ahead of y's last products is 0.3 off the end; the tail edits give 0.3 to 0.4): the longest span is 81.6 to 81.8 in place of 82.3, the time 84.3 to 84.5, 0.954 to 0.957 of before. Rival (masked product 4 and not TensorE is the last, and the tail gives nothing): 85.0, as without them.

84.52 us: 0.9577 of the kernel before, where the changed kernel has 0.9922 (0.9893 in the later comparison). It beats both the kernel before and the changed one. PE's timeline, core 7:

```profile
67.84 0.49 PE L862 MATMUL bank<-xc,consts 128*128 x2
68.17 0.49 PE L843 MATMUL bank<-q_heads 128*128 128x128 f32 x2
...
71.44 1.07 PE L850 MATMUL bank<-probs,vaug 128*32 128x128 f32 x16
```

The identity product fills TensorE's wait for `state`, and y is full 1.55 after the fourth masked product (70.96) in place of 1.77. The median span fell by 0.4 from that of the three edits, a little less than the 0.5 to 0.7 expected.

## Why the prediction was right, and where its steps missed

The time was right (87.3 forecast, 87.28 measured; -0.75 forecast, -0.66 between the medians), its steps less so: in the profiled pair they add up to -0.2, as the start, the router and the second attention each fell 0.2 to 0.3 short and only the maximum of q gave more. The difference to the medians is in the starts: core 7 of the profiled execution drew the latest of eight, 13.72, where their mean is 12.9. z2 stands at 60.15 on core 7, past the 60.0 that the prediction named as the sign that part 1 or part 4 is larger than said; both were, by 0.2 each.

1. *The start, right.* Warmers at 5.54 (forecast 5.65), the load 0.88 (0.85 to 0.95), the warmers 5.55 (5.0), `den_max(1)` +1.87 (+1.7). Both experiments on it, one in each kernel, give 1.8 to 1.9. Rival A's mechanism, sums at half speed, wasn't seen behind 13 warmers on any core; behind six it came on one to four sums, and the kernel was 1.4 us faster all the same.

2. *The maximum of q, 0 forecast, 0.2 gained.* Its reason held: the scans met the product in the scaling's place (2.43 in place of 1.78 [rows 6]). The size, "at most 0.1 us earlier", was short by 0.1; putting it back cost 0.16 in the trace and 0.3 in the time.

3. *z1, right*: -0.34.

4. *The router, +0.1 forecast, +0.3 measured.* The held scan was foreseen (logits 0.53 after their sum, forecast 0.45). What failed is the end of the sum, by which the expert product "now waits for nothing on VectorE and starts 0.1 later". It does wait for nothing on VectorE, but TensorE stood idle for 0.51 ahead of the `place` product:

```profile
52.94 0.41 PE L755 MATMUL bank<-hot,consts 128*128 128x68 f32 x2 [0.51 <-issue]
```

Counted from the switch product, the `bd1` products start 0.88 later than before (0.6 was forecast), and the expert product 0.39 later (0.1). Free of GpSimd's product, z2 comes 0.46 sooner.

5. *Second attention, -2.5 forecast, -2.2 measured.* (a) and (b) came out to a few hundredths: r1 full 2.79 after z2, `rm` 2.91 after it, no idle ahead of it. For (a) that is part luck. Its own terms, a start at 59.0 and 2.05 for eight products, give 61.05, or 2.54 after z2, and not 61.3. The eight took the 2.05, but the first started 0.74 after z2 in place of 0.5: 0.26 behind the end of z2's first half, where the first product on z0 starts 0.06 behind z0. What these 0.2 are is open; between the eight products, which start 0.22 apart, nothing is added. (c) was too dear: the mixes lost 1.1, not 1.5. The individual durations tell how:

```profile
L1160 DVE SCALAR_TENSOR_TENSOR zaug<-probs,small,k_heads x8: 347/352/878, 61.7 to 66.3; 128x128 f32<-128x128 f32 x8
L1160 DVE SCALAR_TENSOR_TENSOR probs<-probs,small,k_heads x2: 340/340/341, 66.8 to 67.0; 128x128 f32<-128x128 f32 x2
```

```profile
64.59 0.99 DVE L1160 SCALAR_TENSOR_TENSOR zaug<-probs,small,k_heads 128x128 f32<-128x128 f32 x2
65.50 1.36 DVE L1160 SCALAR_TENSOR_TENSOR zaug<-probs,small,k_heads 128x128 f32<-128x128 f32 x2
```

```profile
65.51 0.72 POOL L384 TENSOR_TENSOR eu<-eu,fwd_odd 128x256 f32<-128x256 f32 x1
66.32 0.85 POOL L385 TENSOR_SCALAR eu<-eu 128x256 f32<-128x256 f32 x1
```

Behind `rdec` the first mix takes 0.35, the second, from 64.85 to 65.58, 0.73, the third, from 65.50 on, 0.88, and the fourth, from 66.30 to 66.86, 0.56. So there were three meetings, as the prediction said, but unequal ones: 0.38, 0.53 and 0.21 over the 0.35 of a free mix, 1.1 in all. The third mix starts with the sum of 65.51 and ends 0.15 after it. The last instruction, L385, has one SBUF input. It costs only the mix at its start 0.21 (in the late chain a scan 0.17), and the last two mixes beside it take 340. By the Trainium skill (SBUF — State Buffer, "SBUF: two separate sides") VectorE with two SBUF inputs and a GpSimd instruction that reads SBUF exclude each other for the whole instruction. The trace agrees for the products and sums of two SBUF inputs and disagrees for L385, which lets mixes through after the first 0.5 us of its 0.85, and the measurement decides. That it is the number of inputs which makes the difference is my reading; no run changed that alone. The row's 1.15 was the better price than the rule's 1.9, and the 1.5 between them was too much.

(d) and (e) are right: 7.07 from the first masked product to the fourth's end, 7.0 forecast. (f) failed. "Only the last eight products stand behind masked 4" wasn't so: TensorE comes to them 0.7 after the fourth masked product ends, since the identity product, a state product, eight products over two column groups (1.0, not 0.75) and the variance stand ahead of it. y is full 1.77 after masked 4, 0.95 was forecast. This is the step of the prediction that missed most, by 0.8; that masked 4 came 0.4 earlier after z2 than forecast (14.23, 14.64) hides half of it in the sum. The row at 75.17 [rows 8] had the 1.54 for two eights, from which the 0.75 was taken: there the eight of one pair of groups follow directly on those of the other. The queue between `state` and y wasn't added up. Also "2.3 and not 4.6" for the scores counted drains: 2.2 and 3.4.

6. *The tail, +0.3 forecast, +0.36 measured, from other terms.* The `iscale` operations cost 0.22, not 0.1: four steps, each waiting for the last, stand between 78.81 and 79.47, and the ratio with its 0.44 behind them. ScalarE's steps of the variance, forecast at 0.2, cost nothing: the squares of y's second half start 0.04 after it, and the table load starts 2.03 after y before and after. The rest, 0.15 to 0.2, is the last product, which ran at 0.58 in place of 0.40 with the granted clock at 0.91 on core 7 between 80 and 83 us, after 2.9 us in which TensorE had nothing. That wasn't foreseen, so the sum of this step is right by luck. Nine warmers in that stretch brought the mean granted clock to 0.995 to 1.000 on the eight cores (0.972 to 0.981 before them) and the product to 0.49.

The rivals: B's mechanism (cheap collisions) is what the late chain produced on purpose, 1.15 in the longest span (forecast 1.3). C did not come. D came halfway: the interleaving saves 0.55 per half, not 1.15, and going without it costs y 0.2, which is the price said for all of the 1.15.

Open: why what lies around the spans is 1.8 us for some kernels and 2.4 to 2.9 for others. Two of the three share the late chain, the third doesn't, and the kernel of all edits, which has it too, shows 1.8 to 2.2 in most runs.

## What to carry to other kernels

A register load that waits for a DMA at the head of a queue delays all that stands behind it, and what it costs is not its own 0.9 us but what this delay leaves uncovered: put it where the engine waits anyway. Where instructions of VectorE and GpSimd hold each other, ask not whether they collide but which VectorE stretch has idle time to absorb it; the same product cost 0.5 ahead of the logits and nothing 6 us earlier. And when an engine is said to follow another, add up its whole queue from the last thing it waits for to the end, every small product included.

## What the hardware showed that I had not expected

GpSimd's `TENSOR_SCALAR` (one SBUF input, 0.85 us) cost the mix at its start 0.21 us and left the next two at 340 ns, while its two-input sum made a mix 878; masked products with one input in PSUM ran at 1.22 beside any of them. TensorE's sums came to the 2.4 GHz spacing of 0.43 behind six warmers and up to four sums at 0.85, and behind 13 warmers on every core. And 16 products of 32 rows over four row groups (1.17) take a third less time than over two (1.72), not half.
